# PSUM handed out bank by bank, scores signalled in two parts, a new order of steps, later bulk loads

## The edit

The two slots give way to one tensor of six banks. Each step takes as many neighbouring banks as it needs (one or two; S and ST take two and then one), those whose last user stands furthest back in ORDER. Each kind of step has a semaphore for "filled" and one for "freed". S and ST say "filled" after their first two banks and again after the third, and their readers wait for each part. The split of the first attention's projections goes round three buffers in place of two (the third lies over `yT`). The stacking copies of the first three projections are issued half by SyncE and half by ScalarE. The load of the second half of x stands behind ScalarE's share of the first K copies; wo1, wo2 and a_in wait for the third stack; X, bo1 and the identifiers are loaded by SyncE at step MAXT 0 1. GpSimd adds bo1 before it builds the expert masks. The whole of ORDER is new; its first lines are shown.

```diff
-RING = {"PROJ": 1, "V": 1, "S": 2, "MAXT": 1, "ST": 2, "YT": 1, "WO": 1, "TR": 2, "HID": 1, "MOD": 1,
-        "WOA": 1}
+SCORES = ("S", "ST")
+BANKS = 6
 ORDER = """
-    PROJ 0 0 k 0; PROJ 0 0 q 0; PROJ 0 0 q 1; V 0 0; PROJ 0 1 k 0; PROJ 0 1 q 0; V 0 1; S 0 0 0; S 0 0 1;
-    S 0 0 2; S 0 0 3; MAXT 0 0; S 0 1 0; S 0 1 1; PROJ 0 1 q 1;
-    ST 0 0 0; ST 0 0 1; S 0 1 2; S 0 1 3; PV 0 0 0; S 0 2 0; MAXT 0 1; PV 0 0 1; EVAC 0 0 0; WOA; ST 0 0 2;
+    PROJ 0 0 k 0; PROJ 0 0 q 0; PROJ 0 0 q 1; V 0 0; PROJ 0 1 k 0; S 0 0 0; S 0 0 1; S 0 0 2; S 0 0 3; V 0 1;
+    MAXT 0 0; S 0 1 0; PROJ 0 1 q 0; S 0 1 1; PROJ 0 1 q 1; ST 0 0 0; ST 0 0 1; ST 0 0 2; S 0 1 2; S 0 1 3;
+    PV 0 0 0; S 0 2 0; ST 0 0 3; MAXT 0 1; S 0 2 1; S 0 2 2; PV 0 0 1; S 0 2 3; PV 0 0 2; PV 0 0 3; TURN 0 0 0;
 ...
+def banks_needed(step):
+    if step[0] in SCORES:
+        return 2, 1
+    return (2 if step[0] in ("TR", "HID", "MOD") or step[:2] == ("V", 1) else 1,)
+
+def hand_out_banks():
 ...
+        for part, n in enumerate(banks_needed(step)):
+            first = min(range(BANKS - n + 1), key=lambda f: max(last[f + j][0] for j in range(n)))
+            counts = {}
+            for j in range(n):
+                _, user, released = last[first + j]
+                if user is not None:
+                    counts[user] = max(counts.get(user, 0), released)
+                value = RELEASES[kind] * (seen[kind] - 1) + (part + 1 if kind in SCORES else RELEASES[kind])
+                last[first + j] = (i, kind, value)
+            at[step].append(slice(HALF * first, HALF * (first + n)))
+            before[step].append(sorted(counts.items()))
 ...
+def split_before(step):
+    n = NTH[step]
+    back = 3 if step[1] == 0 else 2 if n > ATTN1_PROJ + 2 else 3
+    return step_at("PROJ", n - back) if n > back else None
 ...
+def terms_of(step, queue):
+    if step[1] == 0 and step[2] == 0:
+        return range(queue, TERMS, 2)
+    return range(TERMS) if queue == SPQ else range(0)
 ...
-        slots = [psum(f"slot{i}", [P, 3 * HALF]) for i in range(2)]
+        banks = psum("banks", [P, BANKS * HALF])
 ...
+        def parts_at(step):
+            n = NTH[step]
+            if n <= ATTN1_PROJ:
+                return late_parts if n % 3 == 0 else parts[:, n % 3 - 1]
+            return parts[:, (n - 1) % 2]
 ...
+                if step == ("MAXT", 0, 1):
+                    sp.dma_start(X[:], x_tok).then_inc(in_x, DMA_DONE)
+                    sp.dma_start(bo1_sb[:], bo1.partition_broadcast(P)).then_inc(in_x, DMA_DONE)
+                    sp.dma_start(ids[:], token_ids.partition_broadcast(P)).then_inc(in_ids, DMA_DONE)
 ...
                 if step == ("V", 0, 1):
-                    expert_masks()
                     pool.wait_ge(in_x, 2 * DMA_DONE)
                     for t in range(TILES):
                         ins = pool.tensor_tensor(X[:, t, :], X[:, t, :], bo1_sb[:], ALU.add)
                     ins.then_inc(bias_added, 1)
+                    expert_masks()
 ...
-            act.dma_start(xT[:, :, HALF:TOKENS], x_feat[:, :, HALF:TOKENS]).then_inc(in_x2, DMA_DONE)
 ...
+            for step in (("PROJ", 0, 0, "k", 0), ("PROJ", 0, 0, "q", 0), ("PROJ", 0, 0, "q", 1)):
+                _, _, u, w, m = step
+                act.wait_ge(split_done, NTH[step])
 ...
+                for term in terms_of(step, ACTQ):
+                    act.dma_start(dst[term:STACK:TERMS, u, P // HD * m:P // HD * m + heads, :],
+                                  parts_at(step)[0:rows_of(step), of[term], :]) \
+                        .then_inc(stacked[step], DMA_DONE)
+                if w == "k":
+                    act.dma_start(xT[:, :, HALF:TOKENS], x_feat[:, :, HALF:TOKENS]).then_inc(in_x2, DMA_DONE)
+
+            act.wait_ge(stacked["PROJ", 0, 0, "q", 1], TERMS * DMA_DONE)
             for dst, src in ((wo1_sb, wo1), (wo2_sb, wo2), (a_sb, a_in)):
                 act.dma_start(dst[:], src).then_inc(in_attn, DMA_DONE)
-            act.dma_start(X[:], x_tok).then_inc(in_x, DMA_DONE)
-            act.dma_start(bo1_sb[:], bo1.partition_broadcast(P)).then_inc(in_x, DMA_DONE)
 ...
-                for bank, (qt, kt) in enumerate(((1, 0), (1, 1), (0, 0))):
-                    if bank == 2:
-                        take_bank_2(step)
-                    for j in range(GROUP):
 ...
-                give(mask_blocks(dst, (1, 2), causal_q), step)
+                for part, tiles in enumerate((((1, 0), (1, 1)), ((0, 0),))):
+                    if part:
+                        dst = take(step, part)
 ...
+                    give(mask_blocks(dst, len(tiles) - 1, causal_q), step)
```

More of the change, by code:

```diff
@@ L85 @@
 AX, AXY = mybir.AxisListType.X, mybir.AxisListType.XY
-RING = {"PROJ": 1, "V": 1, "S": 2, "MAXT": 1, "ST": 2, "YT": 1, "WO": 1, "TR": 2, "HID": 1, "MOD": 1,
-        "WOA": 1}
+RELEASES = {"PROJ": 1, "V": 1, "S": 2, "MAXT": 1, "ST": 2, "YT": 1, "WO": 1, "TR": 2, "HID": 1, "MOD": 1,
+            "WOA": 1, "ROUTE": 1, "XT": 1, "HX": 1, "HT": 1, "DX": 1}
+SCORES = ("S", "ST")
+BANKS = 6
 ORDER = """
-    # attention 1: projections, and the maxima of the first batches
-    PROJ 0 0 k 0; PROJ 0 0 q 0; PROJ 0 0 q 1; V 0 0; PROJ 0 1 k 0; PROJ 0 1 q 0; V 0 1; S 0 0 0; S 0 0 1;
-    S 0 0 2; S 0 0 3; MAXT 0 0; S 0 1 0; S 0 1 1; PROJ 0 1 q 1;
-    # attention 1: the loop over groups
-    ST 0 0 0; ST 0 0 1; S 0 1 2; S 0 1 3; PV 0 0 0; S 0 2 0; MAXT 0 1; PV 0 0 1; EVAC 0 0 0; WOA; ST 0 0 2;
[L114 to L130, removed]
-    # attention 2: the loop over groups
[L132 to L144, removed]
-    # FFN, second half, and the results
[L146 to L151, removed]
@@ new lines @@
+    # attention 1
+    PROJ 0 0 k 0; PROJ 0 0 q 0; PROJ 0 0 q 1; V 0 0; PROJ 0 1 k 0; S 0 0 0; S 0 0 1; S 0 0 2; S 0 0 3; V 0 1;
+    MAXT 0 0; S 0 1 0; PROJ 0 1 q 0; S 0 1 1; PROJ 0 1 q 1; ST 0 0 0; ST 0 0 1; ST 0 0 2; S 0 1 2; S 0 1 3;
+    PV 0 0 0; S 0 2 0; ST 0 0 3; MAXT 0 1; S 0 2 1; S 0 2 2; PV 0 0 1; S 0 2 3; PV 0 0 2; PV 0 0 3; TURN 0 0 0;
+    MAXT 0 2; EVAC 0 0 0; EVAC 0 0 1; ST 0 1 0; S 0 3 0; ST 0 1 1; PV 0 1 0; S 0 3 1; S 0 3 2; EVAC 0 1 0;
+    PV 0 1 1; TURN 0 0 1; ST 0 1 2; ST 0 1 3; S 0 3 3; PV 0 1 2; ST 0 2 0; YT 0 0; PV 0 1 3; MAXT 0 3; ST 0 2 1;
@@ new lines @@
+    SPLIT ctx 0; TURN 0 1 0; WO 0 0; EVAC 0 1 1; ST 0 2 2; EVAC 0 2 0; PV 0 2 0; TURN 0 1 1; PV 0 2 1;
+    SPLIT ctx 1; ST 0 2 3; SPLIT ctx 2; PV 0 2 2; TURN 0 2 0; SPLIT ctx 3; RSTD ln1 0; YT 0 1; ST 0 3 0;
+    EVAC 0 2 1; PV 0 2 3; WO 0 1; ST 0 3 1; ST 0 3 2; PV 0 3 0; PV 0 3 1; RSTD ln1 1; TURN 0 2 1; EVAC 0 3 0;
+    ST 0 3 3; YT 0 2; NORM ln1 0; TURN 0 3 0; EVAC 0 3 1; PV 0 3 2; NORM ln1 1; PV 0 3 3; TR x1 0; TURN 0 3 1;
+    WO 0 2; RSTD ln1 2; MULT moe 0 0;
+    # experts, while attention 1 goes on
@@ new lines @@
+    HID moe 0 0; YT 0 3; HID moe 0 1; NORM ln1 2; WO 0 3; RSTD ln1 3; MULT moe 0 1; NORM ln1 3; HID moe 0 2;
+    DOWN moe 0 0; HID moe 0 3; MULT moe 0 2; DOWN moe 0 1; MULT moe 0 3; TR x1 1; RSTD ln2 0; NORM ln2 0;
+    DOWN moe 0 2; DOWN moe 0 3; HID moe 1 0; HID moe 1 1; MULT moe 1 0; MULT moe 1 1; HID moe 1 2; TR xn 0;
+    DOWN moe 1 0; HID moe 1 3; MULT moe 1 2;
+    # attention 2 begins
+    PROJ 1 0 k 0; MULT moe 1 3; DOWN moe 1 1; PROJ 1 0 q 0; PROJ 1 0 k 1; DOWN moe 1 2; RSTD ln2 1;
+    DOWN moe 1 3; PROJ 1 0 q 1; V 1 0; NORM ln2 1; S 1 0 0; TR xn 1; S 1 0 1; PROJ 1 1 k 0; PROJ 1 1 q 0;
@@ new lines @@
+    S 1 0 2; S 1 0 3; WOA; MAXT 1 0; S 1 1 0; S 1 1 1; PROJ 1 1 k 1; S 1 1 2; PROJ 1 1 q 1;
+    # attention 2: the loop over groups
+    ST 1 0 0; ST 1 0 1; S 1 1 3; ST 1 0 2; EVAC 1 0 0; PV 1 0 0; MAXT 1 1; S 1 2 0; PV 1 0 1; S 1 2 1; ST 1 0 3;
+    TURN 1 0 0; EVAC 1 0 1; S 1 2 2; PV 1 0 2; S 1 2 3; PV 1 0 3; ST 1 1 0; ST 1 1 1; ST 1 1 2; PV 1 1 0;
+    MAXT 1 2; TURN 1 0 1; PV 1 1 1; S 1 3 0; PV 1 1 2; EVAC 1 1 0; ST 1 1 3; EVAC 1 1 1; S 1 3 1; S 1 3 2;
+    TURN 1 1 0; SPLIT_B; PV 1 1 3; ST 1 2 0; YT 1 0; S 1 3 3; V 1 1; MAXT 1 3; ST 1 2 1; ST 1 2 2; ST 1 2 3;
@@ new lines @@
+    EVAC 1 2 0; TURN 1 1 1; PV 1 2 0; PV 1 2 1; MOD 1 0; PV 1 2 2; TURN 1 2 0; YT 1 1; EVAC 1 2 1; PV 1 2 3;
+    ST 1 3 0; ST 1 3 1; TURN 1 2 1; ST 1 3 2; PV 1 3 0; SPLIT x 0; YT 1 2; PV 1 3 1; EVAC 1 3 0; MOD 1 1;
+    SPLIT w 0; SPLIT w 1; ST 1 3 3; EVAC 1 3 1; TURN 1 3 0; PV 1 3 2; MOD 1 2; PV 1 3 3;
+    # FFN
+    HID ffn 0 0; MULT ffn 0 0; TURN 1 3 1; SPLIT w 2; HID ffn 0 1; SPLIT w 3; DOWN ffn 0 0; HID ffn 0 2;
+    MULT ffn 0 1; RESIDUAL 0; MULT ffn 0 2; SPLIT w 4; SPLIT w 5; HID ffn 0 3; MULT ffn 0 3; SPLIT w 6;
@@ new lines @@
+    DOWN ffn 0 1; MULT ffn 0 4; HID ffn 0 4; DOWN ffn 0 2; SPLIT x 1; DOWN ffn 0 3; SPLIT w 7; YT 1 3; MOD 1 3;
+    HID ffn 0 5; MULT ffn 0 5; HID ffn 0 6; DOWN ffn 0 4; MULT ffn 0 6; DOWN ffn 0 5; MULT ffn 0 7; HID ffn 0 7;
+    RSTD ln3 0; MULT ffn 1 0; DOWN ffn 0 6;
+    # FFN, second half, and the results
+    HID ffn 1 0; MULT ffn 1 1; DOWN ffn 0 7; RESIDUAL 1; HID ffn 1 1; HID ffn 1 2; NORM ln3 0; RSTD ln3 1;
```

(146 more changed lines are left out.)

45 lines of the change are left out of this document (22 added, 23 removed).

## The computation

```python
x = _layernorm(x + attention(x, Wq, bq, Wk, bk, Wv, bv, Wo, bo))     # causal, rotary factors on q and k
e = minimum(clip(token_ids) // 3125, 3)
x = _layernorm(x + where(expert_ids == e, (silu(x @ ctx[e].T) * (x @ ctx[e].T)) @ ctx[e], ...))
n = rmsnorm(x, ln1_w)
a = causal_attention(n @ Wq2.T, n @ Wk2.T, n @ Wv2.T) @ Wo2.T
mod = 0.1 * tanh(a @ A)
h = rmsnorm(x, ln2_w)
mlp = (silu(h @ W_in.T + mod * (h @ A) @ B) * (h @ W_up.T)) @ W_down.T
x = _layernorm(x + (x + mlp))
```

## The kernel as it stood

| | before |
|---|---|
| time, median of 3 runs | 375.46 us (372.15 to 381.43) |
| profiled execution | 377.8 us |
| its span | 376.0 us |
| TensorE matmuls busy | 312.2 us (83%) |
| VectorE busy | 228.8 us (61%) |
| ScalarE busy | 106.7 us (28%) |
| GpSimd busy | 76.1 us (20%) |
| chain that ended last | TensorE 55%, VectorE 17%, issue 8%, DMA 8%, DMA queue of SyncE 5% |

### One profiled run, no edit

The page is one execution under the profiler, slowest core; times in us unless marked ns, Lnnn a source line. Parts: engine busy times, 40 slices in busy tenths (PEclk is TensorE's granted clock), DMA queues, the critical chain, the costliest instruction groups (busy, mean ns, idle before and its releaser), DMA issues.

```text
span 376.0 us, 6000 instructions
## 1 busy us (share of the span) xinstructions
PE 312.2 (83%) x2408; PEld 217.0 (58%) x2408; DVE 228.8 (61%) x401; ACT 106.7 (28%) x152; POOL 76.1 (20%) x77
## 2 busy tenths in 40 slices
PE   1920779899879859979995886999999999999991
PEld 0400454546435549878773543667766777778771
DVE  0706987767742468696679855575454755475335
ACT  0100002263646521312211142355487323111110
POOL 5049950000000053446106600000000000010001
PEclk9975657999998999989998588799999999999997
DMA  6992430360000000000253037204150000001001
GB/s 186 109 240 49 116 95 4 87 199 4 0 5 0 2 0 2 1 3 0 73 159 105 3 83 192 66 5 128 65 172 2 2 0 0 2 11 47 1 0 56
DMA packets 18516, 21.35 MB, mean 57 GB/s; under 512 B 4169, under 2 KB 15113, under 8 KB 18233
## 3 DMA queue, kind: packets, MB, share of 16 engines
q1 hardware_dynamic: 16112, 17.51, 16.4%
q10 hardware_dynamic: 2377, 3.46, 5.0%
HBM read 9.49 MB, written 1.05 MB: 28 GB/s over the span
## 4 chain that ended last, share of the span: by engine, by line
PE 55%; DVE 17%; issue 8%; DMA 8%; SPq 5%; POOL 3%; ACT 2%; POOLq 0%; DVEq 0%; ACTq 0%
PE slot L861 14%; PE attn_out L997 6%; PE slot L970 6%; PE slot L935 5%; PE slot L947 5%; SPq L398 4%; DMA ks<-parts 3%; DVE neg_max L696 3%; PE attn_out L861 3%; PE slot L896 3%; PE turned_ps L861 3%; PE turned_ps L1013 2%; DVE full L652 2%; POOL probs L511 2%; DMA xT<-x_feat 2%
## 5 line engine op out<-in xcount | busy, mean ns | idle before, releaser
L546 ACT ACTIVATE probs<-slot 128x1024 f32<-128x1024 f32 x64 | 47.9, 811 | 78.8 <-PE slot L947 78.7
L486 POOL TENSOR_TENSOR rstd<-shifted,minus_half 128x2 f32<-128x2 f32 (+1 forms) x10 | 7.8, 784 | 250.1 <-DVE shifted L670 250.1
L696 DVE TENSOR_REDUCE neg_max<-slot 128x4 f32<-128x1024 f32 x32 | 39.0, 1220 | 12.9 <-PE slot L947 12.3
L615 ACT ACTIVATE probs<-slot 128x512 f32<-128x512 f32 (+1 forms) x24 | 17.8, 740 | 89.5 <-PE slot L861 89.5
L935 PE MATMUL slot<-ks,qs 99*128 99x128 bf16 x384 | 32.4, 244 | 10.1 <-DVE full L652 3.2
L935 PEld LDWEIGHTS slot<-ks,qs 99*128 99x128 bf16 x384 | 26.9, 110 | 16.6 <-issue 4.2
L970 PE MATMUL slot<-qs,ks 102*128 102x128 bf16 (+1 forms) x240 | 27.9, 258 | 3.9 <-DMA qs<-max_parts 1.9
L812 DVE TENSOR_TENSOR probs<-probs,slot 128x512 f32<-128x512 f32 x16 | 11.0, 686 | 29.2 <-PE turned_ps L861 15.4
L997 PE MATMUL attn_out<-probs,v 128*32 128x128 f32 (+1 forms) x512 | 28.6, 355 | 0.0
L511 POOL TENSOR_TENSOR probs<-probs,masks 128x512 f32<-128x512 f32 x16 | 20.2, 1286 | 26.9 <-ACT probs L615 26.9
L861 PE MATMUL slot<-xh_h,w_l 128*128 128x512 f32 x64 | 25.3, 395 | 0.0
(11 more groups left out here) (152 smaller groups left out, 670.7 us busy)
## 6 DMA issues: line engine op xcount, KB each, us to landing
qs<-parts SPq DMA_DIRECT2D x48, 128.0 KB, 2.4
ks<-parts SPq DMA_DIRECT2D x24, 128.0 KB, 2.4
w_raw<-w_ffn SPq DMA_DIRECT2D x8, 384.0 KB, 4.8
X<-x_tok ACTq DMA_DIRECT2D x1, 1024.0 KB, 13.5
ctx_sb<-ctx_t SPq DMA_DIRECT2D x1, 1024.0 KB, 5.1
out<-X SPq DMA_DIRECT2D x4, 256.0 KB, 2.5
ks<-parts SPq DMA_DIRECT2D x12, 64.0 KB, 5.6
qs<-max_parts SPq DMA_DIRECT2D x48, 4.0 KB, 1.7
```

The costliest lines, as they stand in the source:

```text
L546: release(act.activation(probs[:, (n - 1) % BUFFERS, banks], slot_of(step)[:, banks], ACT.Exp, scale=SM_SCALE), step)
L615: act.activation(silu[:, n % 2, 0:width], slot_of(step)[:, 0:width], ACT.Silu) \
L696: ins = dve.tensor_reduce(neg_max[:, n % 2, HEADS + h:HEADS + h + GROUP], src[:, 0:2 * HALF].rearrange("p (c h k) -> p h c k", c=2, h=GROU ...
```

## Timing with the edit

The edit saved 3.2% of the run time.

The changed kernel takes 362.09 us (median of 4 runs, 360.44 to 363.13), beside 378.08 us for the kernel before in the same runs: a ratio of 0.9683, with a 95% interval of 0.9587 to 0.9778. The profiled execution has a span of 360.3 us, 15.7 us under the 376.0 us of before. The two traces lie further apart than the ratio says (15.7 us, beside about 12 us): the execution profiled before took 377.8 us, and that kernel's runs go from 372.15 to 381.43 us.

What follows compares the result with a forecast made beforehand. The prediction took the opening to be bound by stacking copies held by load traffic, with TensorE waiting behind them. It summed 375.5 - 17 + 4 - 6 = 358 us, put the likeliest at 356 us, and expected 346 to 365 us.

Steps and rivals of the forecast that it cites:

- the opening: Start of kernel: K lands by 19 us, Q by 23 us; first scores begin near 27 us, 17 us earlier.
- the term of 6 us: Attention loops and experts: single banks and scores read in two parts take 6 us from smaller waits, an estimate.
- The forecast of 356 us: Whole kernel: likeliest time, put below the stated sum of 358 us since the clock may recover sooner.
- an earlier recovery of the clock: Granted clock may recover sooner; given with the likeliest time of 356 us beside the sum of 358 us.
- The charge of 4 us: Second half's Q and V projections move behind the scores into an already full stretch; costs 4 us.
- the clock would bring little at once: From 40 to 60 us: granted clock 0.59, but VectorE busy 17.65 of 20 us, so little gain at once.
- The strongest way to the other side: First attention loop: bulk loads hold up copies of maxima or second half; new order costs another 5 us, ending at 376.
- The FFN: FFN stretch: cannot gain, since TensorE is busy 30.00 of 30 us there.

## Afterwards

### Why the prediction was right about the opening and wrong about the split scores

The main cause of the measured gain is the opening: without X, the identifiers, the output weights and the second half of x on the rings, the stacking copies of the first K and Q land some 2 and 5 us after their issue, and the first scores begin at 25.28 us in place of 43.90, 18.6 us earlier, while the whole span falls by 15.7 us. With those loads put back at the start and all else kept, the kernel took 381.09 us, 0.8% above the kernel before, so nothing was left of the gain. The prediction had this step right in mechanism and size (17 us). The Trainium skill, page "DMA: Bandwidth & Descriptors", section "Issuing engines are not separate DMA queues", says that transfers from different engines run on the same 16 DMA engines and interleave. This trace agrees: with two issuing queues and early loads TensorE still waited 15.45 us for the copies.

The step that failed is the term of 6 us for banks given out singly and scores read in two parts. It counted waits and no price. The waits did go: behind the opening TensorE's fell by 10.9 us (37.4 to 26.5), but its busy time there rose by 13.8 us, of which 4.2 us is work that the opening has less. Signalling in two parts makes TensorE go over to the mask products twice in each score step: a step takes 1.34 us where it took 1.11 us, 0.23 us more, 14.7 us over 64 steps at full clock, part of it hidden. With the masks made together at the end and the rest of the change kept, the kernel took 356.06 us in place of 362.09 (ratios to the kernel before 0.9561 and 0.9683) and attention 2 93.57 us in place of 98.49. Even so attention 2 and the experts came out no shorter than in the kernel before (93.57 beside 93.24 us, 65.50 beside 65.32 us); what was saved behind the opening stands in attention 1. The forecast of 356 us is thus, to the microsecond, the time of the change without its two-part signal; that it fits so well is partly luck, with a kernel before whose own runs lie up to 9 us apart.

The sum was also added wrongly: 375.5 - 17 + 4 - 6 is 356.5 us and not 358, so the likeliest time of 356 us left 0.5 us for an earlier recovery of the clock and not the 2 us that it seems to.

The charge of 4 us for projections that move into attention 1 cannot be seen: that stretch became 4.0 us shorter (85.26 to 81.28 us), 5.5 us shorter without the two-part signal (79.80 us). All that lies behind the opening was forecast at 2 us less (4 - 6); it came to 2.9 us more, and to 3.5 us less without the two-part signal.

That the clock would bring little at once is not borne out. From 40 to 60 us the granted clock rose from 0.59 to 0.95, but the two kernels do different steps there, so that stretch does not price it. With the loads put back attention 1 ran at 0.82 in place of 0.94 and took 8.8 us longer, and TensorE was busy 85.80 us in place of 77.72 for nearly the same products (728 and 730). That puts most of the 8.8 us on the clock; the clock alone was not tried.

The prediction also added the parts as if each stood for itself, and they do not. The opening alone, under the old order and the slots of three, took 373.26 us beside 375.29 us, since what it delays comes back: ScalarE waited 6.33 us for ctx behind X, and with that removed VectorE waited 13.34 us for GpSimd, busy with the late expert masks (374.31 us). With both waits removed it took 365.57 us, 2.3% under the kernel before. In the changed kernel the new order takes both away, and neither wait stands in its trace: with the old order put back alone it took 377.67 us, with ScalarE waiting 6.72 us for ctx again; some of that time is the price of scores signalled in two parts. And the new order needs banks given out singly: with two slots of three it took 385.84 us (1.6% above the kernel before), the experts 77.10 us in place of 65.47.

The strongest way to the other side, that late loads hold up something else, is what these runs met. The prediction named the copies of the maxima or of the second half; in the changed kernel TensorE waits for no transfer from 40 us up to the experts, and those copies landed within 2.0 and 2.7 us at the median where the bulk loads are. What late loads do hold up, under the old order, is ctx and the expert masks.

The FFN was forecast to gain nothing, and gained nothing; the end lost 1.5 us to the order of the last two layer norms.

### What to carry to other kernels

A load that is moved out of the way takes along all that is computed from it: follow its consumers on every engine, down to their place in the queue, before counting the gain. A signal in the middle of a step has a price if it breaks up the engine's own sequence: count the switches between kinds of products that it adds (about 0.115 us each here) beside the waits that it saves. When parts of a change depend on each other, undoing one of them shows its worth inside the change and not alone, so one run must also build up from the other side.

### What the runs showed of the hardware that was not expected

Splitting twelve score products and four mask products into two rounds costs 0.23 us at the full granted clock, about 0.115 us for each added change between the kinds (1.34 against 1.11 us, two changes more). The rows give the mask products weights of 128*64, the score products 99*128 and 102*128. The Trainium skill, page "TensorEngine Tiling (Array Packing)", section "Key Properties", says that a change of tiling mode drains TensorE. The steps of this trace fit that; no run separates it from other costs of going back and forth.

A wait can cost TensorE its clock for longer than the wait itself. With the loads back at the start, TensorE had been granted its upper level from 53 us on; then it stood for 3.82 us (timeline), and from 60 to about 73.5 us it was granted the lower level although it was busy nearly all the time:

```profile
60.76 0.61 PE L1017 MATMUL banks<-qs,ks 102*128 102x512 bf16 x1 [3.82 <-DVE neg_max L749]
```

From 60 to 80 us that run had a mean clock of 0.66, the changed kernel 1.00 (stretches, in that order):

```profile
60.00:80.00 20.00, 19.02 (x149) 9.28 (x150) 14.12 (x22) 5.73 (x8) 0.29 (x1) 0.66 0.30 81
60.00:80.00 20.00, 20.00 (x240) 10.78 (x233) 12.65 (x20) 9.49 (x14) 11.99 (x11) 1.00 0.57 181
```

The early loads alone do not decide this: the kernel before has them too, and was granted 0.97 in the same 20 us. Nor does such a wait always cost as much: with two slots of three and the new order, TensorE's wait of 3.74 us up to 119.33 us was followed by the lower level too, but it was back at the upper one by 124 us.
